# A four-layer kernel whose third layer moves its gate to GpSimd, its residual to TensorE and ScalarE, and its rank matmul ahead of the output projection

### Which function is being tuned?

```python
# t: windows of 8 x 8 tokens, C = 128, d_in = 256, d_state = 16, dt_rank = 8
tn = (t - mu) * rsqrt(var + 1e-05) * ln_g + ln_b
xz = tn @ W_in + b_in
xi, z = xz[..., :d_in], xz[..., d_in:]
xc = silu(causal depthwise conv of xi, 4 taps, + conv_b)
dbl = xc @ W_x                       # dt_rank + B + C rows: the "rank matmul"
delta = softplus(dr @ dt_w + dt_b)
A = -exp(A_log)
h = exp(delta * A) * h + (delta * xc) * B_t      # the scan over 64 tokens
y = sum over states of h * C_t, + xc * D
y = y * silu(z)                                   # the gate
out = y @ W_out + b_out                           # the output projection
return out + x                                    # the residual
```

### Which lines change?

VectorE loses the gate (a multiply of l_y_acc in PSUM by silu(z)) and the residual add. The gate becomes a ScalarE copy of l_y_acc into l_y_gated (unit 2 of ScalarE's order, ahead of the next chunk's silu passes) and a GpSimd multiply in place (before the state multiply of unit 1). The residual becomes one more matmul, identity times the chunk of x_all, in the sum of the output projection, and a ScalarE copy back to x_all (unit 5). The rank matmul goes from unit 5 to unit 3, into the other bank of l_front and ahead of the output projection; the step that forms delta's argument goes from unit 6 to 4, and the softplus steps on ScalarE and GpSimd go one unit up.

```diff
             def front(q, v, back):
-                if v == 5:
+                if v == 3:
+                    pe.wait_ge(zs_done, zs.value(1))
+                    for h in range(DH):
+                        m = nc.tensor.matmul(PF[0:BCR + DTR, 1, :], w_bcr[:, h, :], XC[:, q, h, :], start=(h == 0), stop=(h == DH - 1))
+                    m.then_inc(bc_mm, 1)
+                    zs.n += DH
+                if v == 4:
+                    pe.wait_ge(zs_done, zs.value())
                     if back:
                         pe.wait_ge(added, ad.next())
-                    else:
-                        pe.wait_ge(zs_done, zs.value())
-                    for h in range(DH):
-                        m = nc.tensor.matmul(PF[0:BCR + DTR, 0, :], w_bcr[:, h, :], XC[:, q, h, :], start=(h == 0), stop=(h == DH - 1))
-                    m.then_inc(bc_mm, 1)
-                if v == 6:
                     pe.wait_ge(bc_copied, bcc.next())
...
-            def project_out():
+            def project_out(n):
                 nc.tensor.matmul(PF[:, 0, :], out_b[:], ones_row[:], start=True, stop=False)
+                nc.tensor.matmul(PF[:, 0, :], ident[:], windows(X[:, cols(n)]).rearrange("p h n w -> p n h w"), start=False, stop=False)
                 for h in range(DH):
                     m = nc.tensor.matmul(PF[:, 0, :], w_out[:, h, :], YG[:, h, :], start=False, stop=(h == DH - 1))
                 m.then_inc(op_mm, 1)
...
                         if back:
-                            pe.wait_ge(gated, gt.next())
+                            pe.wait_ge(y_copied, yc.next())
                         for h in range(DH):
                             nc.tensor.matmul(PY[:, h, :], skip[:, h, :], XC[:, q, h, :], start=True, stop=False)
                     if v == 3:
                         if more:
-                            zs.n += DH
+                            front(1 - q, v, back)
                         if back:
-                            pe.wait_ge(zs_done, zs.value())
-                            project_out()
+                            if more:
+                                pe.wait_ge(zs_done, zs.value())
+                            pe.wait_ge(gated, gt.next())
+                            project_out(i - 1)
...
+            def take_sums():
+                accd.n += UNITS
+                act.wait_ge(acc_mm, accd.value())
+                nc.scalar.copy(YG[:], PY[:]).then_inc(y_copied, 1)
+
+            def residual(n):
+                act.wait_ge(op_mm, opm.next())
+                nc.scalar.copy(windows(X[:, cols(n)]), by_window(PF[:, 0, :])).then_inc(added, 1)
...
+                    if v == 2 and back:
+                        take_sums()
+                    if v == 5 and back:
+                        residual(i - 1)
                     if more:
                         front(1 - q, v, True, back)
...
-            def gate(q):
-                accd.n += UNITS
-                dve.wait_ge(acc_mm, accd.value())
-                nc.vector.tensor_tensor(YG[:], PY[:], ZS[:, q], ALU.mult).then_inc(gated, 1)
-
-            def residual(n):
-                dve.wait_ge(op_mm, opm.next())
-                xc = windows(X[:, cols(n)])
-                nc.vector.tensor_tensor(xc, xc, by_window(PF[:, 0, :]), ALU.add).then_inc(added, 1)
...
-                    if v == 1 and back:
-                        gate(1 - q)
-                    if v == 4 and back:
-                        residual(i - 1)
...
+            def gate(q):
+                pool.wait_ge(y_copied, yc.next())
+                nc.gpsimd.tensor_tensor(YG[:], YG[:], ZS[:, q], ALU.mult).then_inc(gated, 1)
+
             def chunk(i, q, back, more, more2):
                 for v in range(UNITS):
+                    if v == 1 and back:
+                        gate(1 - q)
                     pool.wait_ge(scanned, scn.next())
                     pool.wait_ge(acc_mm, accf.next())
```

More of the change, by code:

```diff
@@ L904, in mamba @@
         hb_done, da_done, scanned, hc_done, acc_mm = (sem(n) for n in ("hb_done", "da_done", "scanned", "hc_done", "acc_mm"))
-        gated, op_mm, added = sem("gated"), sem("op_mm"), sem("added")
+        y_copied, gated, op_mm, added = sem("y_copied"), sem("gated"), sem("op_mm"), sem("added")
         block = ctx.enter_context(nc.Block())
@@ L937, in _ @@
             dpr, sq, nrm, ad, xc, zs, bcc = (Tally() for _ in range(7))
-            hcd, gt = Tally(RING), Tally()
+            hcd, gt, yc = Tally(RING), Tally(), Tally()
             pe.wait_ge(zeroed, ZEROED)
@@ L1011, in chunk @@
                         accumulate(UNITS - 2 + v)
-                    if more:
+                    if more and v != 3:
                         front(1 - q, v, back)
@@ L1023, in _ @@
                 lead(1, v, True)
-            chunk_ = [(dpr, 1), (sq, 1), (nrm, 1), (ad, 1), (xc, DH), (zs, DH), (bcc, 1), (hcd, UNITS), (gt, 1)]
+            chunk_ = [(dpr, 1), (sq, 1), (nrm, 1), (ad, 1), (xc, DH), (zs, DH), (bcc, 1), (hcd, UNITS), (gt, 1), (yc, 1)]
             chunks(pe, chunk, chunk_)
@@ L1028, in _ @@
             pe.wait_ge(gated, gt.next())
-            project_out()
+            project_out(NCH - 1)
         @block.scalar
@@ L1033, in _ @@
             cen, var, vln, cvm, zm, bcm, dpm, ab, ex, pls, dld, scf = (Tally() for _ in range(12))
-            dxd, hbd, lsd, gt = Tally(), Tally(), Tally(), Tally()
+            dxd, hbd, lsd, gt, accd, opm = Tally(), Tally(), Tally(), Tally(), Tally(RING), Tally()
             act.wait_ge(zeroed, ZEROED)
@@ L1062, in front @@
                     nc.scalar.preload_act_table_set("natural_log_exp_and_others")
-                if v == 6:
+                if v == 3:
                     act.wait_ge(bc_mm, bcm.next())
-                    nc.scalar.copy(BCD[0:BCR + DTR, :], PF[0:BCR + DTR, 0, :]).then_inc(bc_copied, 1)
-                if v == 8:
+                    nc.scalar.copy(BCD[0:BCR + DTR, :], PF[0:BCR + DTR, 1, :]).then_inc(bc_copied, 1)
+                if v == 7:
                     act.wait_ge(dp_mm, dpm.next())
@@ L1069, in front @@
                     nc.scalar.activation(RL[:], PF[:], ACT.Relu).then_inc(dp_read, 1)
-                if v == 9:
+                if v == 8:
                     act.wait_ge(abs_done, ab.next())
@@ L1074, in front @@
                     nc.scalar.activation(DEL[:, q], EX[:], ACT.Identity, bias=vec[:, 13:14]).then_inc(plus_done, 1)
-                if v == 10:
+                if v == 9:
                     act.wait_ge(plus_done, pls.next())
                     nc.scalar.activation(REST[:], DEL[:, q], ACT.Identity, bias=vec[:, 12:13]).then_inc(less_done, 1)
-                if v == 11:
+                if v == 10:
                     nc.scalar.preload_act_table_set("natural_log")
@@ L1118, in _ @@
             chunks(act, chunk, [(cen, 1), (var, 1), (vln, 1), (cvm, DH), (zm, DH), (bcm, 1), (dpm, 1), (ab, 1), (ex, 1), (pls, 1), (dld, 1),
-                                (scf, UNITS), (dxd, 1), (hbd, UNITS), (lsd, 1), (gt, 1)])
+                                (scf, UNITS), (dxd, 1), (hbd, UNITS), (lsd, 1), (gt, 1), (accd, UNITS), (opm, 1)])
+            take_sums()
+            residual(NCH - 1)
         @block.vector
@@ L1132, in _ @@
             bcl = [Tally() for _ in range(RING)]
-            hbd, da, scn, hcf, accd, opm = Tally(), Tally(), Tally(RING), Tally(), Tally(RING), Tally()
+            hbd, da, scn, hcf = Tally(), Tally(), Tally(RING), Tally()
             def normalise():
@@ L1167, in chunk @@
                     scn.n += 1
-                    if v == 1 and back:
-                        gate(1 - q)
-                    if v == 4 and back:
-                        residual(i - 1)
             normalise()
             normalise()
[L1175 to L1178, removed]
+            chunks(dve, chunk, [(rsd, 1), (dtx, 1), (hbd, UNITS), (da, UNITS), (scn, UNITS), (hcf, UNITS)] + [(t, 16 * GR // RING) for t in bcl])
         @block.gpsimd
         def _(pool):
-            scn, accf, lsd, lnd, rst, dld = Tally(RING), Tally(), Tally(), Tally(), Tally(), Tally()
+            scn, accf, lsd, lnd, rst, dld, yc = Tally(RING), Tally(), Tally(), Tally(), Tally(), Tally(), Tally()
             def softplus(v, q):
-                if v == 8:
+                if v == 7:
                     pool.wait_ge(less_done, lsd.next())
                     nc.gpsimd.tensor_tensor(REST[:], REST[:], EX[:], ALU.subtract).then_inc(rest_step, 1)
-                if v == 10:
+                if v == 9:
                     pool.wait_ge(ln_done, lnd.next())
                     nc.gpsimd.tensor_tensor(DEL[:, q], DEL[:, q], RL[:], ALU.add).then_inc(rest_step, 1)
-                if v == 11:
+                if v == 10:
                     rst.n += 2
@@ L1194, in softplus @@
                     nc.gpsimd.tensor_tensor(DEL[:, q], DEL[:, q], REST[:], ALU.subtract).then_inc(del_done, 1)
-                if v == 12:
+                if v == 11:
```

(8 more changed lines are left out.)

### What does the profiler show before the change?

One profiled execution on the slowest core, in us unless ns is written; L12 is line 12 of the kernel. 1 busy time (PEld: TensorE's weight loads), 2 busy tenths in 40 slices (PEclk: granted clock), 3 DMA queues, 4 the chain that ended last, 5 costly groups with the idle time before them and its releaser, 6 DMA issues. The chain is left out here.

```text
span 6380.2 us, 97770 instructions
## 1 busy us (share of the span) xinstructions
PE 5726.3 (90%) x24940; PEld 1842.9 (29%) x24940; DVE 5240.8 (82%) x6585; ACT 4349.7 (68%) x6882; POOL 4956.1 (78%) x3376
## 2 busy tenths in 40 slices
PE   5999999999999999999999999868888888888878
PEld 2222222222222222222222222223333333333335
DVE  7777777777777777777777777559999999999986
ACT  3777766777767677777677777666666666666633
POOL 2888887888888888888788888627877877877851
PEclk8999999999999999999999999979999999999989
DMA  1000000000000000000000000014444444444421
GB/s 64 0 1 1 0 1 1 1 1 0 1 1 0 2 0 1 1 0 1 1 0 1 0 0 1 4 54 141 143 141 145 143 142 143 142 144 141 146 77 53
DMA packets 80501, 293.39 MB, mean 46 GB/s; under 512 B 6725, under 2 KB 8560, under 8 KB 79728
## 3 DMA queue, kind: packets, MB, share of 16 engines
q1 hardware_dynamic: 78988, 289.68, 13.2%
q10 hardware_dynamic: 1252, 0.64, 0.0%
HBM read 279.81 MB, written 10.49 MB: 45 GB/s over the span
## 5 line engine op out<-in xcount | busy, mean ns | idle before, releaser
L373 POOL TENSOR_TENSOR prob_sums<-prob_sums,probs 128x512 f32<-128x512 f32 x2560 | 3255.4, 1272 | 534.8 <-ACT probs L511 358.0
L511 ACT ACTIVATE probs<-scores,qk_scale 128x512 f32<-128x512 f32 x4096 | 2497.6, 690 | 985.3 <-PE scores L572 961.0
L401 DVE TENSOR_REDUCE block_max<-ring 128x1 f32<-128x512 f32 x4096 | 2602.8, 685 | 620.9 <-PE ring L551 611.6
L551 PE MATMUL ring<-k_stack,q_stack 96*128 96x512 f16 x4096 | 1570.1, 389 | 124.7 <-DVE k_stack L412 82.1
L1204 POOL TENSOR_TENSOR l_state_c<-l_state,l_bc_rows 128x1024 f32<-128x1024 f32 x512 | 1203.7, 2360 | 401.3 <-DVE l_state L1166 396.5
L585 PE MATMUL out_acc<-probs,v_tiles 128*32 128x512 f32 x8192 | 1478.9, 606 | 38.6 <-POOL prob_sums L373 30.1
L572 PE MATMUL scores<-q_stack,k_stack 98*128 (+1 forms) x4096 | 1404.5, 384 | 39.4 <-DVE q_stack L422 22.1
L586 PE MATMUL out_acc<-probs,ones_sq 128*1 128x512 f32 x2560 | 1308.1, 592 | 0.0
L1166 DVE TENSOR_TENSOR_SCAN l_state<-l_decay,l_h_in 128x1024 f32<-128x1024 f32 x512 | 1170.1, 2285 | 16.6
L984 PE MATMUL l_y_acc<-l_state_c,l_ident 128*128 128x512 f32 x2048 | 1023.2, 634 | 178.4 <-POOL l_state_c L1204 178.3
L1096 ACT ACTIVATE l_decay<-l_delta,l_A 128x504 f32<-128x504 f32 x1024 | 669.7, 706 | 377.4 <-DVE l_state L1166 229.4
(11 more groups left out here) (220 smaller groups left out, 3956.0 us busy)
## 6 DMA issues: line engine op xcount, KB each, us to landing
l_bc_rows<-l_bc_dram SPq DMA_DIRECT2D x256, 1024.0 KB, 5.1
x_all<-in_x SPq DMA_DIRECT2D x4, 2048.0 KB, 15.0
out<-out_tile SPq DMA_DIRECT2D x32, 256.0 KB, 2.0
l_bc_dram<-l_bc_rank SPq DMA_DIRECT2D x32, 64.0 KB, 4.9
conv_wt<-in_l_wt SPq DMA_DIRECT2D x1, 576.0 KB, 22.6
conv_wr<-in_l_wr SPq DMA_DIRECT2D x1, 576.0 KB, 3.6
qk_w<-in_qk_w ACTq DMA_DIRECT2D x1, 256.0 KB
l_w_in<-in_l_w_in SPq DMA_DIRECT2D x1, 256.0 KB
```

What stands on the lines that cost most here:

```text
L373: nc.gpsimd.tensor_tensor(PA[:, q, :], src(0) if i == 0 else PA[:, q, :], src(e), ALU.add).then_inc(sum_done, 1)
L401: nc.vector.reduce_max(M8[:, n % DT, n // DT:n // DT + 1], bank, AX.X).then_inc(free, 1)
L511: nc.scalar.activation(P[:, j % NP, k, :], S[:, 2 * (j % 2) + k, :], ACT.Exp, scale=t.qk_scale[:, 1:2]).then_inc(exp_done, 1)
L551: m = nc.tensor.matmul(bank, QS[nh % 2][0:96, bass.ds(nc_ * CH + (n % DT) * 128, 128)], KS[nh % 2][0:96, (n // DT) * CH:(n // DT + 1) * CH ...
```

### What were the times without the change?

| what | value |
| --- | --- |
| time, median of 3 (lowest to highest) | 6381.86 us (6375.63 to 6384.35) |
| profiled execution: its own time / its span | 6382.09 us / 6380.2 us |
| granted TensorE clock, mean over the span | 0.965 |
| 4800 to 5400 us, all inside layer 2: VectorE busy | 589.82 of 600 us |
| same stretch: TensorE / GpSimd / ScalarE busy | 519.73 / 474.83 / 391.35 us |
| GpSimd multiply, 128x1024 (L1204, L1197) | 2360 ns each |
| ScalarE pass over PSUM, 128x1024 (L1069) | 1015 ns each |
| ScalarE copy of one PSUM bank (L1065, 40x512) | 579 ns each |
| TensorE, 512 columns of f32: mean of one of the two passes of a matmul (L990) | 618 ns |
| ACT table load (L1055) | 1283 ns each |

### Did it help?

About level: a run takes 0.41% more time than it did.

The changed kernel took 6408.95 us (median of 6 runs, 6402.16 to 6413.82) against 6383.45 us before (6 runs): a ratio of 1.0041, 95% interval 1.003 to 1.0052, so it is slower by 25.5 us. VectorE did get rid of its work: its busy time on the page fell from 5240.8 to 5194.2 us, by 46.6 us. But the span rose from 6380.2 to 6407.5 us, so VectorE's idle time rose by 46.6 + 27.3 = 73.9 us.

The account below looks back on a forecast made before the run. VectorE was taken to bound layer 2, at 57.8 us a chunk after the change: 6381.9 - 45 (31 chunks) + 3.4 (tail) + 3 (collisions) = about 6343 us, within 6331 to 6368 us.

Parts of the forecast that it names:

- VectorE's share: Layer 2, VectorE: gate and residual cost 1.00 + 0.46 = 1.46 us a chunk; removing them leaves 57.8 of 59.25 us.
- The tail: End of the last chunk: a copy, a slower GpSimd multiply and a matmul lengthen it once, by some 3.4 us.
- the sum for what could take VectorE's place: TensorE, per chunk: 52.7 us of work with the residual's matmul, silu wait growing to about 4.5 us, 57.2 us in all.
- gives its softplus steps more room: GpSimd, per chunk: 21 multiplies of 2.36 us fill 49.6 us; the earlier rank matmul eases its softplus steps.
- The strongest rival: TensorE full from the extra matmul and slower clock: within 10 us of 6409 with its work unchanged; no chance given.
- The other rival: Softplus steps moved up further than what they wait for; moving them back should give 6345 to 6370 us; no chance given.
- the slower case: Neither TensorE wait shrinks; copy and matmul add 2.2 us to each of 31 chunks, 6450 us; chance of slower 0.07.

### Why was the prediction wrong?

The prediction was 6343 us, 40 us less than before; the kernel took 6409 us, 25.5 us more.

- **VectorE's share was right.** Removing the gate and the residual was said to take 1.46 us off each chunk's 59.25 us and leave 57.8 us. VectorE's busy time fell by 46.6 us, which is 1.46 us for each of the 32 chunks, and in two kernels that differ from the changed one only in the order of one engine the chunk took 57.88 and 57.71 us. The tail was said to grow by 3.4 us and grew by 3.7 us (210.2 to 213.9).
- **The step that failed was the sum for what could take VectorE's place.** It took TensorE's work of 52.7 us, plus a wait for the silu that grows from 2.9 to 4.5 us, and came to 57.2 us, "just under VectorE's 57.8 us". It let TensorE's wait of 4.9 us for GpSimd shrink to nothing and gave no reason. GpSimd lies on the same loop, so that wait stayed at 4.6 us, and the one for the silu was 3.6 us. With the measured waits the same sum is 52.7 + 4.6 + 3.6 = 60.9 us, above VectorE's 57.8 us as the measured mean of 60.03 us is.
- **GpSimd was counted by its load and not by its order.** The prediction said that 49.6 us of multiplies fit and that the earlier rank matmul "gives its softplus steps more room". The steps on GpSimd were moved up by a unit, 3.58 us of VectorE's time. From the table load ahead of the silu to the first GpSimd step passed 31.4 us before (5044.19 to 5075.63) and 29.5 us after (4992.81 to 5022.34): what the step waits for came only 1.9 us sooner. So GpSimd, which works in order, waited 3.2 us a chunk instead of 0.4, with a state multiply standing behind the wait whose scan had ended 5.4 us earlier (5016.92 against 5022.34).

The main cause: the change put ScalarE's copy of l_y_acc, which needs the last sums of the old chunk, ahead of the table load and the silu that start the front of the next chunk, and put GpSimd's softplus steps ahead of a state multiply that those last sums need. Last sums, copy, silu, z, rank and output projection, softplus, GpSimd's multiplies and last sums again became a closed loop of 60.03 us a chunk on average, where VectorE alone needs 57.8 us. Four measurements show it. With the copy moved behind the silu passes and nothing else the kernel took 6339.06 us; with GpSimd's four steps moved back by one unit and nothing else it took 6339.78 us; neither changes any engine's work. With the copy done twice it took 6444.15 us, 1.11 us a chunk for 1.01 us. With the gate alone back on VectorE, and so no copy, it took 6363.15 us, 58.73 us a chunk.

TensorE's granted clock has a share in the length of that turn. The z projection and the skip matmuls (which add xc * D to the sums) stand on it, behind TensorE's wait for the silu, and ran wholly or in part at half speed. In two neighbouring chunks of the changed kernel they took 6.89 and 5.60 us, and the chunks took 60.46 and 59.17 us: 1.29 us each time. In a chunk before the change with the clock at 1.00 they took 2.16 + 1.88 = 4.04 us. From these numbers an estimate of the turn at that clock is 59.17 - (5.60 - 4.04) = 57.6 us, hardly less than VectorE's 57.8 us. So the order closes the loop, and by this estimate the slow clock on it makes up most of what it has above VectorE's work; no run changes the clock alone. Where VectorE sets the pace the same slow matmuls cost little: before the change a chunk with 4.04 us of them took 59.24 us and one with 5.48 us took 59.25 us.

The strongest rival was that TensorE is full, by the added matmul and a lower clock. As the whole cause it falls: TensorE had the same work in the two kernels that took 6339 us, and there it was busy for 538.63 and 531.30 of 600 us, more than the 518.61 of the changed kernel. The slow clock alone isn't enough either: with GpSimd's steps back the z projection and the skip took 3.78 and 2.96 us in one chunk, about as long as in the changed kernel. The other rival, that moving the rank matmul and the softplus steps up does the harm by itself, falls as well: with the rank matmul and all softplus steps back the kernel took 6427.92 us, 19 us more. The price of the residual's matmul by itself stays open, since with the residual back on VectorE the late output projection held VectorE up for 3.0 us a chunk and the kernel took 6445.12 us. A kernel with both the copy and GpSimd's steps moved back wasn't tried.

The forecast did name the slower case, that neither of TensorE's waits shrinks, at 6450 us. Their sum went from 7.8 to 8.2 us a chunk, so that is the way it went, though for 0.84 us a chunk and not 2.2 us; it deserved more than a chance of 0.07.

The Trainium skill, in "Perfetto Trace Analysis", section "Identifying the Most-Contended Engine", says to take the engine with the highest occupancy and to optimise it first. Before the change the trace agrees, VectorE at 98% of the stretch; after it VectorE is at 94%, and the change that shortened its work made the kernel slower, so the rule found the limit and not the loop just beneath it.

A part of the loop is ScalarE's table load, 1.28 us, between the copy and the silu. The Trainium skill, in "ScalarE: Activation LUTs", section "What ACT_TABLE_LOAD costs", has 1283 ns for it, which the trace confirms, and about 1380 ns more for a drain, which it doesn't show: the load began 0.02 us after the copy ended (5054.20 to 5054.22), and the silu passes 1.29 us after the load began.

### What carries over to other kernels?

When work moves off the engine that is full, look for the longest loop through the other engines' queues before believing the sum of busy times: follow one chunk from an instruction to the same instruction of the next chunk, and compare that turn with what the full engine will need afterwards. In this kernel an instruction that waits for the end of the old chunk did better behind those that start the new one, and a step should be moved up only by as much as what it waits for has moved. The size of an engine's load says nothing here: moving one copy on ScalarE, busy two thirds of the time, was worth 70 us. And matmuls that stand behind a wait on the loop are priced by the granted clock that the rows show there, not by their time elsewhere.

### What did the runs show of the hardware?

TensorE's clock was mostly low right where the loop makes it wait. The rows give the start, the duration, the instruction and the idle time before it: z and skip in a chunk of the changed kernel, then in two neighbouring chunks of the kernel with the rank matmul and the softplus steps back in their old units.

```profile
5056.72 3.78 PE L980 MATMUL l_front<-l_x_norm,l_w_in 128*128 128x512 f32 x4 [3.57 <-ACT l_xc L1058]
5060.29 3.11 PE L1003 MATMUL l_y_acc<-l_xc,l_skip_diag 128*128 128x512 f32 x4
```

```profile
5251.30 2.16 PE L979 MATMUL l_front<-l_x_norm,l_w_in 128*128 128x512 f32 x4 [3.57 <-ACT l_xc L1057]
5253.30 1.88 PE L1002 MATMUL l_y_acc<-l_xc,l_skip_diag 128*128 128x512 f32 x4
...
5310.74 3.50 PE L979 MATMUL l_front<-l_x_norm,l_w_in 128*128 128x512 f32 x4 [3.56 <-ACT l_xc L1057]
5314.03 2.10 PE L1002 MATMUL l_y_acc<-l_xc,l_skip_diag 128*128 128x512 f32 x4
```

In the changed kernel, after 3.57 us of idle time, the granted clock was 0.50 of full speed, the 1.2 GHz level, from 5056.7 to 5060.3 us. The idle time alone doesn't settle it: in the other kernel the same wait was followed by a granted clock of 1.00 in the first chunk and of 0.55 in the second (5310.7 to 5314.2 us). There the chunk with 4.04 us of z and skip took 59.45 us and the one with 5.60 us took 60.98 us, 1.53 us more for 1.56 us of slower matmuls. With GpSimd's softplus steps one unit later and nothing else changed, the z projection and the skip took 3.78 and 2.96 us in one chunk, yet the kernel took 6339.78 us, with VectorE busy for 588.84 of 600 us.
